# State input of the late scan steps made on turned operands by ScalarE and TensorE, with GpSimd taking more of the multiply by C

### What does this kernel compute?

```python
def step(h, inp):
    x_t, dt_t, B_t, C_t = inp
    dA = jnp.exp(dt_t[:, :, None] * A[None])
    dBx = dt_t[:, :, None] * B_t[:, None, :] * x_t[:, :, None]
    h = h * dA + dBx
    y = jnp.einsum('bdn,bn->bd', h, C_t)
    return (h, y)
xs = (x_act.transpose(1, 0, 2), dt.transpose(1, 0, 2), Bc.transpose(1, 0, 2), Cc.transpose(1, 0, 2))
h0 = jnp.zeros((B, D_INNER, D_STATE), x_act.dtype)
_, ys = jax.lax.scan(step, h0, xs)
y = ys.transpose(1, 0, 2) + x_act * D
y = y * jax.nn.silu(z)
return jnp.einsum('bld,md->blm', y, out_proj_w)
```

### What does the change do?

From step TURNED = 18 the product u * B of blocks 1 to 3 is made in turned form: with tokens on the partitions, B of a state is one value for each partition, so ScalarE makes the product as four scaled copies (one for each 128 tokens, three blocks wide), and TensorE turns it back, four transposes for each block, into the PSUM banks that held dA of these blocks; dA of them goes to SBUF. GpSimd then makes u * B of block 0 alone, and multiplies blocks 0 to 2 by C; VectorE multiplies block 3. The turned u and B are made once, in steps 15 to 17, in PSUM bank 0. The four late z blocks, which pass through that bank, move from steps 13 to 16 into steps 13 and 14. Before step 18 GpSimd makes u * B in four instructions where it made it in two. In the expert stage the counters of the slot tiles continue those of the shared experts; those lines and the added semaphores of that kind are left out below.

```diff
--- before.py
+++ after.py
@@ -154,6 +154,34 @@
+TURNED = NS + 2
+def dBx_count(i, k):
+    return KI * i + k + 1 if i < TURNED else KI * TURNED + i - TURNED + 1
+def all_dBx(i):
+    return dBx_count(i, KI - 1)
+def by_pool(i):
+    return 1 if i < TURNED else KI - 1
+def pmul_count(i, k):
+    return i + 1 if i < TURNED else TURNED + (i - TURNED) * (KI - 1) + k + 1
+def all_pmul(i):
+    return pmul_count(i, by_pool(i) - 1)
 def o_stages(step):
...
@@ -316,6 +344,12 @@
         sp_l = dBx[:, 1, :, :]
+        uT = late_e
+        bT = x_in_flat[:, TH:TH + TPH * NS]
+        dA_at = TH + TPH * NS
+        dA_sb = x_in_flat[:, dA_at:dA_at + 2 * (KI - 1) * TH].rearrange("p (b k t) -> p b k t", b=2, k=KI - 1)
+        dA_of = lambda i, k: dA_sb[:, i % 2, k - 1, :] if i >= TURNED and k else ps[:, 2 + k % 2, :]
+        dBx_of = lambda i, k: ps[:, 2 + k % 2, :] if i >= TURNED and k else dBx[:, i % 2, k, :]
...
@@ -428,6 +462,10 @@
         dA_ready = sem("dA_ready")
+        uT_ready = sem("uT_ready")
+        uT_kept = sem("uT_kept")
+        dBxT_ready = sem("dBxT_ready")
+        dBx_turned = sem("dBx_turned")
         dBx_ready = sem("dBx_ready")
...
@@ -548,7 +582,7 @@
                 if i >= 2:
-                    sp.wait_ge(dBx_ready, 2 * (i - 1))
+                    sp.wait_ge(dBx_ready, all_dBx(i - 2))
                 sp.dma_start(b_of(i), bc_rows[h, n:n + 1, :].broadcast_to([P, TH])).then_inc(b_loaded[i % 2], DMA)
...
@@ -557,7 +591,7 @@
                 if i >= 2:
-                    sp.wait_ge(pmul_done, i - 1)
+                    sp.wait_ge(pmul_done, all_pmul(i - 2))
                     sp.wait_ge(c_ready, i - 1)
...
@@ -657,20 +691,21 @@
                 pool.wait_ge(b_loaded[i % 2], (i // 2 + 1) * DMA)
-                for k in (0, 2):
+                for k in range(1 if i >= TURNED else KI):
                     if i >= 2:
-                        pool.wait_ge(scanned, KI * (i - 2) + k + 2)
-                    nc.gpsimd.tensor_tensor(dBx[:, i % 2, k:k + 2, :], dtx[:, k:k + 2, h * TH:(h + 1) * TH],
-                                            b_of(i).unsqueeze(1).broadcast_to([P, 2, TH]),
-                                            ALU.mult).then_inc(dBx_ready, 1)
+                        pool.wait_ge(scanned, KI * (i - 2) + k + 1)
+                    nc.gpsimd.tensor_tensor(dBx[:, i % 2, k, :], dtx[:, k, h * TH:(h + 1) * TH], b_of(i), ALU.mult).then_inc(dBx_ready, 1)
...
                     pool.wait_ge(y_acc_pool, i - 1)
-                pool.wait_ge(scanned, KI * i + 1)
-                nc.gpsimd.tensor_tensor(hc[:, i % 2, 0, :], hs[:, i % 2, 0, :], c_sb[i % 2], ALU.mult).then_inc(pmul_done, 1)
+                if i >= TURNED:
+                    pool.wait_ge(y_acc, i - 1)
+                for k in range(by_pool(i)):
+                    pool.wait_ge(scanned, KI * i + k + 1)
+                    nc.gpsimd.tensor_tensor(hc[:, i % 2, k, :], hs[:, i % 2, k, :], c_sb[i % 2], ALU.mult).then_inc(pmul_done, 1)
...
@@ -989,25 +1024,48 @@
-            def accumulate(i):
+            def accumulate(i, ks=range(KI)):
...
                     pe.wait_ge(ym_ready, h * KI)
-                for k in range(KI):
+                for k in ks:
                     if i == 0:
                         pe.wait_ge(xin_ready, KI + k + 1)
-                    if k == 0:
-                        pe.wait_ge(pmul_done, i + 1)
-                    elif k == 1 or last:
-                        pe.wait_ge(cmul_done, i + k)
+                    if k < by_pool(i):
+                        pe.wait_ge(pmul_done, pmul_count(i, k))
+                    elif k == by_pool(i):
+                        pe.wait_ge(cmul_done, i + 1)
                     mm = nc.tensor.matmul(ps[:, 4 + k, :], ident[:, :], hc[:, i % 2, k, :], start=(n == 0), stop=(n == NS - 1))
...
+            def b_transposes():
+                pe.wait_ge(z_ready, NH * KI)
+                for j in range(TPH):
+                    mm = nc.tensor.transpose(ps[:, 0, j * NS:(j + 1) * NS], xd_rows[0:NS, TH + j * P:TH + (j + 1) * P], ident[0:NS, 0:NS])
+                mm.then_inc(uT_ready, 1)
+            def u_transposes(k):
+                pe.wait_ge(u_done, NH * KI)
+                pe.wait_ge(uT_kept, k)
+                for j in range(TPH):
+                    mm = nc.tensor.transpose(ps[:, 0, j * P:(j + 1) * P], dtx[:, k, TH + j * P:TH + (j + 1) * P], ident[:, :])
+                mm.then_inc(uT_ready, 1)
+            def input_transposes(i, k):
+                pe.wait_ge(dBxT_ready, (i - TURNED + 1) * TPH)
+                pe.wait_ge(scanned, KI * i + k - 1)
+                for j in range(TPH):
+                    mm = nc.tensor.transpose(ps[:, 2 + k % 2, j * P:(j + 1) * P], dBx[:, i % 2, k, j * P:(j + 1) * P], ident[:, :])
+                mm.then_inc(dBx_turned, 1)
             def skip_term(h):
...
@@ -1017,7 +1075,7 @@
                 if tt == 0:
-                    pe.wait_ge(z_ready, NH * KI)
+                    pe.wait_ge(uT_kept, KI)
                 for k in range(KI):
...
@@ -1046,10 +1104,23 @@
                     dt_projection(1, i - 9)
-                if 0 <= i - 13 < KI:
-                    late_z(i - 13)
-                if i:
+                if i in (13, 14):
+                    late_z(2 * (i - 13))
+                if i == NS - 1:
+                    b_transposes()
+                if i in (NS, NS + 1):
+                    u_transposes(1 + 2 * (i - NS))
+                if i >= TURNED:
+                    for k in range(1, KI):
+                        input_transposes(i, k)
+                        accumulate(i - 1, [k - 1])
+                    accumulate(i - 1, [KI - 1])
+                elif i:
                     accumulate(i - 1)
+                if i in (13, 14):
+                    late_z(2 * (i - 13) + 1)
+                if i == NS:
+                    u_transposes(2)
                 if i % NS == NS - 1:
...
@@ -1320,6 +1391,26 @@
                 nc.scalar.activation(ps[:, 1, :], c_sb[i % 2], ACT.Copy).then_inc(c_ready, 1)
+            def keep_uT(k):
+                act.wait_ge(uT_ready, k + 1)
+                if k:
+                    nc.scalar.activation(uT[:, k, :], ps[:, 0, :], ACT.Copy).then_inc(uT_kept, 1)
+                else:
+                    nc.scalar.activation(bT, ps[:, 0, 0:TPH * NS], ACT.Copy).then_inc(uT_kept, 1)
+            def input_T(i):
+                h, n = divmod(i, NS)
+                act.wait_ge(uT_kept, KI)
+                if i - 2 >= TURNED:
+                    act.wait_ge(dBx_turned, (i - 1 - TURNED) * (KI - 1))
+                else:
+                    act.wait_ge(scanned, KI * (i - 1))
+                for j in range(TPH):
+                    nc.scalar.activation(dBx[:, i % 2, 1:KI, j * P:(j + 1) * P], uT[:, 1:KI, j * P:(j + 1) * P], ACT.Copy,
+                                         scale=bT[:, j * NS + n:j * NS + n + 1]).then_inc(dBxT_ready, 1)
...
@@ -1357,9 +1448,12 @@
                 for k in range(KI):
-                    if KI * i + k >= 2:
-                        act.wait_ge(scanned, KI * i + k - 1)
-                    nc.scalar.activation(ps[:, 2 + k % 2, :], dt_[:, k, h * TH:(h + 1) * TH], ACT.Exp,
+                    if i < TURNED or k == 0:
+                        if KI * i + k >= 2:
+                            act.wait_ge(scanned, KI * i + k - 1)
+                    elif i >= TURNED + 2:
+                        act.wait_ge(scanned, KI * (i - 2) + k + 1)
+                    nc.scalar.activation(dA_of(i, k), dt_[:, k, h * TH:(h + 1) * TH], ACT.Exp,
                                          scale=a_neg[:, k, n:n + 1]).then_inc(dA_ready, 1)
...
@@ -1372,6 +1466,8 @@
                         take_late_x(LATE_X.index(KI * i + k))
+                    if k == 1 and i in (NS, NS + 1):
+                        keep_uT(1 + 2 * (i - NS))
                 if i == NS + 7:
...
@@ -1385,8 +1481,15 @@
                     late_ln()
-                if 0 <= i - 13 < KI:
-                    take_late_z(i - 13)
+                if i in (13, 14):
+                    take_late_z(2 * (i - 13))
+                    take_late_z(2 * (i - 13) + 1)
+                if i == NS - 1:
+                    keep_uT(0)
+                if i == NS:
+                    keep_uT(2)
+                if TURNED <= i + 1 < NH * NS:
+                    input_T(i + 1)
                 if i == NS + 9:
...
@@ -1707,7 +1810,7 @@
                 t = slice(h * TH, (h + 1) * TH)
-                dve.wait_ge(dBx_ready, 2 * (h + 1) * NS)
+                dve.wait_ge(dBx_ready, all_dBx((h + 1) * NS - 1))
                 for k in range(KI):
...
@@ -1732,13 +1835,15 @@
                 if i >= 2:
-                    dve.wait_ge(pmul_done, i - 1)
+                    dve.wait_ge(pmul_done, all_pmul(i - 2))
                     dve.wait_ge(h_kept, min(i - 1, NS))
                 for k in range(KI):
-                    if k % 2 == 0:
-                        dve.wait_ge(dBx_ready, 2 * i + k // 2 + 1)
```

(39 more changed lines are left out.)

### What does the profiler show before the change?

How to read it: one execution, slowest core, us unless ns; L and a number is a source line. 1 busy time by engine, 2 the same in 40 slices (tenths; PEclk the granted TensorE clock), 3 DMA queues, 4 the chain that set the end, 5 groups by cost and what they waited for, 6 DMA issues and landing times.

```text
span 698.2 us, 8152 instructions
## 1 busy us (share of the span) xinstructions
PE 595.2 (85%) x2550; PEld 316.1 (45%) x2550; DVE 494.6 (71%) x811; ACT 329.0 (47%) x617; POOL 287.5 (41%) x209
## 2 busy tenths in 40 slices
PE   5789999989999898969998957968778998999950
PEld 2454434434454463554433323423333766777730
DVE  1679878863446739998989999999999565233226
ACT  2414666657423215645667854445456232333313
POOL 1000000011200001059988958989892003677635
PEclk9979999999999999988999989996899999899985
DMA  4769400000200000112222214131320971233323
GB/s 143 222 175 227 177 2 3 2 1 1 99 1 0 1 0 0 51 40 86 67 89 87 68 60 122 60 89 62 120 76 0 281 234 51 83 107 100 96 104 124
DMA packets 25823, 57.79 MB, mean 83 GB/s; under 512 B 4179, under 2 KB 10067, under 8 KB 24276
## 3 DMA queue, kind: packets, MB, share of 16 engines
q1 hardware_dynamic: 20919, 46.95, 22.1%
q0 software_dynamic: 3232, 8.23, 4.1%
q10 hardware_dynamic: 1632, 2.10, 1.0%
HBM read 47.73 MB, written 9.44 MB: 82 GB/s over the span
## 4 chain that ended last, share of the span: by engine, by line
PE 51%; DVE 28%; issue 8%; ACT 6%; POOL 3%; DMA 2%; DVEq 0%; POOLq 0%; SPq 0%; ACTq 0%
DVE arena L1741 13%; PE ps L890 6%; PE ps L1152 6%; PE ps L806 5%; DVE arena L1515 4%; PE ps L791 4%; PE ps L1170 4%; PE ps L773 4%; PE ps L900 3%; PE ps L908 3%; PE ps L1005 2%; ACT ps L1362 2%; PE ps L724 2%; PE ps L1072 2%; PE ps L1023 1%
## 5 line engine op out<-in xcount | busy, mean ns | idle before, releaser
L663 POOL TENSOR_TENSOR arena<-arena 128x1024 f32<-128x1024 f32 x64 | 151.5, 2389 | 38.7 <-DVE arena L1704 30.7
L1005 PE MATMUL ps<-arena,ident 128*128 128x512 f32 x256 | 131.7, 657 | 27.1 <-DVE arena L1754 22.0
L1741 DVE TENSOR_TENSOR_SCAN arena<-ps,arena 128x512 f32<-128x512 f32 x128 | 150.4, 1233 | 5.2 <-ACT ps L1362 4.8
L1362 ACT ACTIVATE ps<-arena,cols 128x512 f32<-128x512 f32 x128 | 87.4, 686 | 86.8 <-DVE arena L1741 86.7
L1214 ACT ACTIVATE arena<-ps 128x512 f32<-128x512 f32 (+1 forms) x152 | 81.5, 577 | 65.8 <-PE ps L794 50.2
L1515 DVE TENSOR_REDUCE arena<-ps 128x1 f32<-128x512 f32 (+3 forms) x152 | 91.1, 655 | 15.9 <-PE ps L776 8.6
L1005 PEld LDWEIGHTS ps<-arena,ident 128*128 128x128 f32 x256 | 51.0, 208 | 101.7 <-issue 57.0
L609 POOL DMA_DIRECT2D arena<-arena x8 | 4.7, 584 | 147.5 <-DVE arena L1510 147.5
L773 PE MATMUL ps<-arena 96*128 96x512 bf16 (+3 forms) x192 | 59.3, 345 | 4.8 <-DVE arena L1515 4.5
L890 PE MATMUL ps<-x_feat,arena 128*128 128x512 f32 x128 | 56.6, 594 | 3.2 <-DVE arena L1618 1.9
L1754 DVE TENSOR_TENSOR arena<-arena,ps 128x1536 f32<-128x1536 f32 x31 | 54.4, 1754 | 5.1 <-PE ps L1005 4.2
(11 more groups left out here) (212 smaller groups left out, 935.6 us busy)
## 6 DMA issues: line engine op xcount, KB each, us to landing
arena<-bc_rows SPq DMA_DIRECT2D x64, 256.0 KB, 3.4
arena<-in_w_gu SPq DMA_DIRECT2D x4, 1408.0 KB
scratch<-arena SPq DMA_DIRECT2D x8, 384.0 KB, 3.2
arena<-scratch SPq DMA_DIRECT2D x16, 192.0 KB, 4.0
arena<-in_w_dn SPq DMA_DIRECT2D x4, 704.0 KB
arena<-scratch SPq DMA_DIRECT2D x16, 128.0 KB, 3.9
arena<-results SPq DMA_DIRECT2D x4, 512.0 KB, 5.0
x_feat<-in_x_feat ACTq DMA_DIRECT2D x4, 256.0 KB, 5.8
```

The costliest lines, as they stand in the source:

```text
L663: nc.gpsimd.tensor_tensor(dBx[:, i % 2, k:k + 2, :], dtx[:, k:k + 2, h * TH:(h + 1) * TH], b_of(i).unsqueeze(1).broadcast_to([P, 2, TH]), ...
L1005: mm = nc.tensor.matmul(ps[:, 4 + k, :], ident[:, :], hc[:, i % 2, k, :], start=(n == 0), stop=(n == NS - 1))
L1362: nc.scalar.activation(ps[:, 2 + k % 2, :], dt_[:, k, h * TH:(h + 1) * TH], ACT.Exp, scale=a_neg[:, k, n:n + 1]).then_inc(dA_ready, 1)
L1741: nc.vector.tensor_tensor_scan(hs[:, i % 2, k, :], ps[:, 2 + k % 2, :], dBx[:, i % 2, k, :], h_last[:, k, n:n + 1] if h else 0.0, ALU.mult ...
```

### What were the times without the change?

| what | value |
|---|---|
| time, median of 3 (lowest to highest) | 699.79 us (698.43 to 701.79) |
| profiled execution | 700.0 us, span 698.2 us, granted clock 0.935 |
| scan loop | the first instruction of L1741 starts at 307.1 us; VectorE ends its last multiply by C at 530.6 us |
| busy, span: PE / DVE / ACT / POOL | 595.2 / 494.6 / 329.0 / 287.5 us |
| busy, 436 to 540 us: PE / DVE / ACT / POOL | 81.97 / 102.06 / 56.16 / 83.85 us of 104 |
| copy of C into PSUM, L1322 ACT, 128x512 | 582 ns, x15 from 436 to 540 us |
| addition of one block, L1005 PE, 128x512 | starts 0.43 us apart near 479 us, 0.85 us near 474 us |

### What was predicted before the run?

VectorE was taken to bound steps 18 to 31: 6.51 - 5.65 = 0.86 us a step, times 14 = 12 us, less about 2 us of preparation, net 10 us. Predicted 689.5 us, range 683.5 to 697.5.

### Did it help?

New time over old: 0.9924, so faster.

The changed kernel takes 695.40 us (median of 8 runs, 693.93 to 698.65) against 701.19 us of the kernel before beside it (8 runs, 698.43 to 703.90). The ratio is 0.9924, with a 95% interval of 0.9901 to 0.9947: faster by 0.8%, 3.7 to 6.9 us. The profiled execution has a span of 692.1 us and a mean granted clock of 0.952.

A forecast was written before the change was run, and what follows sets the result against it.

The forecast's parts named there:

- VectorE paces the steps: State steps 18 to 31: VectorE fills each 6.51 us step; with its multiply cut to one block it needs 5.45 us.
- slip: Allowance of 0.2 us a step, since each group of four transposes must land within about one scan of 1.20 us.
- Fourteen equal steps: Steps 18 to 31: each falls from 6.51 to 5.65 us, 0.86 us a step, times 14 = 12 us.
- just fits: TensorE in steps 18 to 31: at full clock, each transpose group, with block 3's addition, lands within a 1.20 us scan.
- What follows the loop shifts with it: Behind step 31: the work after the loop starts earlier by the loop's saving; no separate size given.
- Preparation costs about 2 us: Ahead of the late loop: two z blocks each in steps 13 and 14, and mamba_out's wait, cost about 2 us.
- The other cause that was named: Preparation: mamba_out, the output projection, waits for the turned u; part of the about 2 us.
- ScalarE near its limit, GpSimd below: Steps 18 to 31: ScalarE's work sums to 5.4 us a step, GpSimd's to 4.75, against VectorE's 5.45.
- The clock as the strongest risk: Late loop: TensorE at 1.2 GHz makes steps 7.4 us; two in three so, kernel about 706 us; no separate chance.

### Why was the prediction wrong?

**The cause.** The change takes 1.08 us a step off VectorE, as forecast, but the kernel's time does not show it in all 14 steps. In steps 18 to 20 TensorE's queue became the limit; in the last step the shorter multiply brought nothing, because TensorE set the end there already; and the new order in TensorE's queue started its leftover work behind the loop 2.1 us later. So the kernel gained 5.8 us by the medians (701.19 to 695.40 us, timed side by side), where 10.3 were forecast (699.79 us, an earlier median of the kernel before, to 689.5).

**VectorE paces the steps: right, and shown.** The forecast gave 5.45 us for VectorE's four scans and its multiply over one block, and 5.65 us with slip. Undisturbed steps took 5.43 us against 6.51 before. With the multiply of blocks 1 and 2 given back to VectorE and the turned product kept, they took 6.50 us and the kernel 704.4 us, slower than before the change: the turned product gains nothing by itself, it only frees GpSimd for the multiply. That GpSimd needs to be freed is an estimate and no run shows it: two products over two blocks (2.3 us each in the kernel before) and three multiplies (1.19 us each) would be 8.2 us a step. Over steps 21 to 31 the forecast counted 9.5 us, and the traces show 9.15 up to the start of the last multiply.

**Fourteen equal steps: this is the step that failed.** The forecast multiplied 0.86 us by 14. Steps 18 to 20 also hold the output projection of the first half, whose result VectorE needs before the next step. In them the change cost 1.0 us (21.87 to 22.87) where the forecast had a gain of 2.6: a miss of 3.6 us. The projection stood in TensorE's queue behind 12 transposes and the additions, VectorE waited 1.32 us for it in each step, and with the projection moved ahead of the last two additions the three steps took 19.04 us and the kernel 692.4 us. The forecast made no sum of TensorE's work for these steps, and both of its prices for it were misread. An addition of one block was put at 0.43 us, but 0.43 us is one matmul instruction, and a block takes two of them (128 additions are 256 instructions in the profile of the kernel before), 0.86 us. Four transposes were put at 0.88 us, which is what eight take; four take 0.44 us. With the forecast's prices TensorE would have had 4 x 0.43 + 3 x 0.88 + 1.74 = 6.1 us in such a step, seemingly under VectorE's 6.3. By the prices in the trace a step's TensorE work is 4 x 0.86 + 3 x 0.44 = 4.8 us, and with the projection's 1.74 us it is 6.5 us: over VectorE's 5.43 + 0.85 of residual and statistics, before any wait. In one place the two errors cancel, and there the forecast was right by luck: a group of transposes with the addition beside it was 0.88 + 0.43 = 1.31 us and is 0.44 + 0.86 = 1.30, so "just fits" within a scan of 1.20 us held, and VectorE waited for transposes in one step of the late loop only. The Trainium skill (FP8 and Floating Point Precision, TensorE Precision Notes) puts true FP32 at four passes through the array; by that rule, with one column a cycle assumed, 512 columns at 2.4 GHz would be an estimate of 0.85 us a block, and the trace agrees with 0.86.

**What follows the loop shifts with it: failed too.** VectorE's last multiply ended 9.3 us earlier (537.2 to 527.9 us), TensorE's shared expert started only 6.05 us earlier (540.17 to 534.12). Of the missing 3.3 us, 1.2 us are the shorter last multiply, for which nothing had waited before: TensorE had worked without a pause from the end of step 30's multiply, 530.6 us, to the shared expert. The other 2.1 us come from the new order. The change puts the additions of step 30 between the transposes of step 31, and some of those wait for step 31's first scan. From the start of that scan to TensorE's skip term (the term x * D of the result, 3.43 us of matmuls) it took 4.89 us in place of 2.82, and to the shared expert 11.76 in place of 9.69. With the multiply of blocks 1 and 2 given back to VectorE and the steps at 6.50 us again, these were 4.90 and 11.77 us: the order costs the 2.1 us, and the faster loop does not. With the skip term done in steps 23 to 26, the stretch from the start of the last multiply to the shared expert fell from 6.94 to 3.51 us and the kernel to 692.7 us; the same edit in the kernel before gained only 1.43 us there.

**Preparation costs about 2 us: right in kind, too small in size.** The last four blocks of the gate z, two each in steps 13 and 14, were named. From step 13 to step 18 the trace shows +2.66 us (and three other kernels with these pairs 3.4 us over the kernel before). The forecast saw one more copy on ScalarE (0.6 us); the true cost is the wait behind it, 3.94 us for a block that TensorE makes at 1.2 GHz after an idle stretch of 7.38 us. With the blocks spread over steps 13 to 15 that stretch took 46.59 us in place of 48.23 and the kernel 693.0 us. The other cause that was named, the output projection waiting for the turned u, does not show: VectorE waited 0.71 us for the first projection in the kernel before, and no more than that in any kernel with the change.

**ScalarE near its limit, GpSimd below: right.** ScalarE was busy 29.52 of 30 us between 470 and 500 us, GpSimd 27.46, and VectorE waited for it once, 0.61 us in the step that holds the first half's layer norm. The scaled copy was estimated at 0.52 us and measured 0.53. The Trainium skill (ScalarE: Activation LUTs, What ACT_TABLE_LOAD costs) gives 186 ns plus 0.833 ns an element, 93 ns for a pointer operand and 93 ns of overlap. By that rule the estimate for 384 elements is 599 ns long and 506 ns apart, and the trace agrees with a median length of 600 ns and four in 2.12 us, 507 ns apart.

**The clock as the strongest risk: it didn't come about.** The forecast feared 1.2 GHz in the late loop. The granted clock there was 1.00 from 443 to 528 us, with TensorE busy 57.2 of 62 us from 466 us on; in the kernel before it was 0.74 between 470 and 500 us, where TensorE was busy 23.1 of 30 us and stood idle 1.9 to 2.8 us ahead of several steps' additions. The added transposes came with a higher clock. The price of that risk was also too high: with the prices above, two groups of transposes with their addition take 2 x (0.44 + 0.86 + 0.44) = 3.5 us at half clock and not 4.4, and a step about 6.5 us and not 7.4. The lower clock did cost time, but in step 13, where TensorE had been idle: the z block there took 3.75 us, and one at the full clock 1.88.

**The sum.** Forecast -12 + 2 = -10 us. The misses are +3.6 (steps 18 to 20), +2.1 (the order behind the loop), +0.3 (9.15 us for the 9.5 of steps 21 to 31) and +0.4 (the stretches ahead of step 18 together): -3.6 us, which is what the two traces differ by from the loop on (3.7). The medians say 5.8 us, the ratio 3.7 to 6.9. The rest of the gap isn't settled: the time up to the loop scatters by some 4 us from trace to trace, and the stretch behind the start of the shared expert took 156.7 to 156.9 us in five kernels derived from the changed one, 158.0 in the changed one's own trace and in that of before. With the projection, the skip term and the z blocks all moved, the kernel took 687.3 us, ratio 0.981, some 13 us under the kernel before; 1.4 us of that is the part of the skip term that could be had without the change. So the forecast's mechanism and its size were there to be had, and the order of TensorE's and ScalarE's other work kept much of it away.

### What carries over to other kernels?

When work is moved off the engine that paces a loop, don't multiply the saving by the number of steps: list the steps that hold other work, and for each of them add up every engine's queue in its order, up to the result that the pacing engine needs next. Put what has a waiting reader ahead of what only accumulates. Then ask what the end of the loop waits for: a saving on an engine that the end doesn't wait for counts for nothing there, and old work that is put between new work with waits of its own starts later. Leftover work can often be done some steps earlier in a free slot. Price an operation by all its instructions, not by the spacing of two rows, and count how many operations a row stands for.

### What did the hardware show beyond that?

- VectorE's scans cost 1.20 us with GpSimd busy beside them for 27.46 of 30 us, as they had. Each of them has one operand in SBUF and one in PSUM. One VectorE multiply with both operands in SBUF (128x2048, in step 13) took 4.31 us in the kernel before and 3.24 us in the one after, and the GpSimd product beside it 4.39 us against a usual 2.39 in the kernel before. The Trainium skill (SBUF — State Buffer, SBUF: two separate sides) says that VectorE with two SBUF inputs and GpSimd exclude each other for whole instructions; these rows agree, but no run here isolates it.
- Transposes of 128x128 FP32 cost TensorE 0.44 us for four, back to back (eight, one instruction record each, take 0.88 us); at 2.4 GHz twelve of them are 1.3 to 1.5 us a step.
- A late z block of four matmul instructions took 3.75 us after 7.38 us of TensorE idleness (granted clock 0.53 from 403 to 410 us) and 1.88 us in step 14.
